# A two-layer transformer kernel: batch 1's entry, the later keys' split, the score columns and one GpSimd addition change place

## What was changed

Batch 1's input is loaded and normalised at the start, into a second input buffer; its turning and its queries' projection stand at the last expert of the first turn, in other PSUM banks; its keys' projection and both splits stand behind the turning of batch 0's maxima, and the first exponentials no longer wait for the keys' split. For every later-layer batch ScalarE rounds the keys once instead of also writing them in float32, and VectorE forms the remainder from PSUM. The turning of the key scores stands ahead of the value projection and waits for the scores alone, with the two banks exchanged. GpSimd's addition of the output bias waits for the second of the two mask steps (maskB).

```diff
-CHAIN = (("xT1", 0), ("in1", 1), ("values_in1", 1), ("turn_scores1", 1), (("ahead1", 0), 1),
-         (("ahead1", 1), 3), (("ahead1", 2), 4), (("ahead1", 3), 5), ("ranks1", 6), ("split_q1", 6),
+CHAIN = (("xT1", 0), ("in1", 1), ("turn_scores1", 1), (("ahead1", 0), 1), ("values_in1", 2),
+         (("ahead1", 1), 3), (("ahead1", 2), 4), (("ahead1", 3), 5), ("values_own1", 5), ("ranks1", 6), ("split_q1", 6),
...
                 add(("expert_turn0", e))
+                if e == EXPERTS - 1 and first:
+                    add("xTn")
...
                 add(("expert_out0", e))
+                if e == EXPERTS - 1 and first:
+                    add("queriesn")
...
-    add("negate0", ("ffn_in1", 0), "turn_maxima0", ("ffn_in1", 1), ("ffn_mul1", 0), ("ffn_in1", 2), ("ffn_mul1", 1), ("ffn_in1", 3), ("ffn_mul1", 2))
+    add("negate0", ("ffn_in1", 0), "turn_maxima0")
     if first:
-
-        add("statisticsn", "normalizen", "xTn", "inn")
-    add("splitn", ("ffn_mul1", 3))
+        add("split_qn", "keysn", "split_kn")
+    add(("ffn_in1", 1), ("ffn_mul1", 0), ("ffn_in1", 2), ("ffn_mul1", 1), ("ffn_in1", 3), ("ffn_mul1", 2))
+    if not first:
+        add("splitn")
+    add(("ffn_mul1", 3))
     add("routen")
...
-        xs = sb("xs", [P, NB, C])
+        xs = [sb(f"xs{n}", [P, NB, C]) for n in range(2)]
...
+        def entry_banks(b):
+
+            return (g_ps, u_ps) if b == 1 else (score_banks[0], score_banks[1])
...
-            return score_banks[2] if last_turn else score_banks[1]
+            return score_banks[2] if last_turn else score_banks[0]
 
         def values_bank(last_turn):
-            return y_ps[:, :] if last_turn else score_banks[0]
+            return y_ps[:, :] if last_turn else score_banks[1]
...
+            load_x(1)
...
-                        if following is not None:
+                        if following is not None and j is not None:
                             pe.wait_ge(k_split[0], at(k_split[0], following, 1))
...
             def values_in1(b, last_turn):
-                pe.wait_ge(srow_ready, at(srow_ready, b, 1))
+                pe.wait_ge(q_rounded[1], at(q_rounded[1], b, 1))
...
             def key_score_columns(b, last_turn):
                 pe.wait_ge(srow_ready, at(srow_ready, b, 1))
-                if not last_turn:
-                    pe.wait_ge(q_rounded[1], at(q_rounded[1], b, 1))
...
             def gathered_in(b):
-                pe.wait_ge(k_rounded[1], at(k_rounded[1], b, 1))
+                pe.wait_ge(k_left, at(k_left, b, 1))
...
+            def split_keys1(b):
+
+                high, middle, low = [kparts[1][:, s, :] for s in SLOT_K]
+                dve.wait_ge(k_rounded[1], at(k_rounded[1], b, 1))
+                for a, w, c in KEY_RUNS:
+                    last = nc.vector.scalar_tensor_tensor(kf[:, a:a + w], scores[0][:, c:c + w], bk1[:, 0:1], high[:, a:a + w],
+                                                          ALU.add, ALU.subtract)
+                last.then_inc(k_left, 1)
+                dve.wait_ge(k_left, at(k_left, b, 1))
+                step(b, 1, nc.vector.tensor_copy(middle, kf))
+                nc.vector.tensor_tensor(low, kf, middle, ALU.subtract).then_inc(k_split[1], 1)
+                dve.wait_ge(k_split[1], at(k_split[1], b, 1))
...
-            statistics(0, 0, xs)
-            normalize_tokens(0, 0, xs)
+            for b in range(2):
+                statistics(b, 0, xs[b])
+                normalize_tokens(b, 0, xs[b])
...
             def round_keys(b):
                 act.wait_ge(k_psum[1], at(k_psum[1], b, 1))
-                for a, w, c in ((0, 384, 0), (384, 320, 512)):
-                    nc.scalar.activation(kf[:, a:a + w], scores[0][:, c:c + w], ACT.Identity, bias=bk1[:, 0:1])
-                for a, w, c in ((0, 384, 0), (384, 320, 512)):
+                for a, w, c in KEY_RUNS:
                     last = nc.scalar.activation(kparts[1][:, SLOT_K[0], a:a + w], scores[0][:, c:c + w], ACT.Identity,
                                                 bias=bk1[:, 0:1])
...
                     elif name == "ranks1":
-                        if i is None:
-                            pool.wait_ge(srow_ready, at(srow_ready, b, 1))
+                        pool.wait_ge(maskB_ready, at(maskB_ready, b, 1))
                         pool.wait_ge(x1_ready, at(x1_ready, b, 1))
```

More of the change, by code:

```diff
@@ L97 @@
 MAXIMA0, MAXIMA1, EXPS0, EXPS1 = len(MAX_TILES0), len(MAX_TILES1), len(EXP_TILES0), len(EXP_TILES1)
-VEC_STEPS = (7, 66, 13)
+VEC_STEPS = (7, 63, 11)
 ROWS_SET = (1, 3, 13)
 ONES = float(np.full(2, 0x3F80, np.uint16).view(np.float32)[0])
-CHAIN = (("xT1", 0), ("in1", 1), ("values_in1", 1), ("turn_scores1", 1), (("ahead1", 0), 1),
[1 row of a table removed]
+CHAIN = (("xT1", 0), ("in1", 1), ("turn_scores1", 1), (("ahead1", 0), 1), ("values_in1", 2),
[1 row of a table added]
          ("picks1", 7), ("gather1", 8), ("keys_in1", 9), ("split_k1", 10), ("gathered_in1", 10),
@@ L434, in build @@
         hb_flat = [h[:, :, :].rearrange("p t c -> p (t c)") for h in hb]
-        ffn_rooms = {False: (xn[1], hf, (qval, qmag)), True: (xs, hf_last, hb_flat)}
+        ffn_rooms = {False: (xn[1], hf, (qval, qmag)), True: (xs[B % 2], hf_last, hb_flat)}
         dq = [nc.dram_tensor(f"dq{n}", [SPLITS, C, T], BF16).ap() for n in range(2)]
@@ L463, in build @@
         waited = sig("waited", 0)
+        stat_step = [sig(f"stat_step{n}", 2) for n in range(2)]
         vec_step = [sig(f"vec_step{n}", VEC_STEPS[n]) for n in range(3)]
-        x_loaded = sig("x_loaded", 16)
+        x_loaded = [sig("x_loaded_even", 16), sig("x_loaded_odd", 16)]
         var_ready = pair("var_ready", 1)
@@ L475, in build @@
         k_rounded = pair("k_rounded", 1)
+        k_left = sig("k_left", 1)
         v_ready = pair("v_ready", 1)
@@ L589, in part_tokens @@
             return slice(P * PARTS[part][0], P * PARTS[part][-1] + P)
+        KEY_RUNS = ((0, 384, 0), (384, 320, 512))
         N_FIRST, N_EXPERTS, N_WEIGHTS, N_FFN = 3, (3, 4), 10, 5
@@ L610, in load_x @@
             def load_x(b):
-                sp.dma_start(xs[:, :, :], ins["L0_attn_x"][bass.ds(b, 1)].rearrange("a (n p) c -> p (a n) c", p=P)
-                             ).then_inc(x_loaded, 16)
+                sp.dma_start(xs[b % 2][:, :, :], ins["L0_attn_x"][bass.ds(b, 1)].rearrange("a (n p) c -> p (a n) c", p=P)
+                             ).then_inc(x_loaded[b % 2], 16)
             load.n = 0
@@ L687, in turn @@
                     stack_keys1(j)
-                if n is not None:
+                if n is not None and n > 1:
                     sp.wait_ge(moe_added, at(moe_added, i, 1))
@@ L796, in project_in0, with queries_in0, keys_in0 @@
                     pe.wait_ge(exp_done[1], at(exp_done[1], j, EXPS1))
[L797 to L800, removed]
+                queries_in0(b)
+                keys_in0(b)
+            def queries_in0(b):
+                pe.wait_ge(xnT_ready[0], at(xnT_ready[0], b, 1))
+                nc.tensor.matmul(entry_banks(b)[0], wqk[0][:, 0, :], xnT[:, :], start=True, stop=True).then_inc(q_psum[0], 1)
+            def keys_in0(b):
+                nc.tensor.matmul(entry_banks(b)[1], wqk[0][:, 1, :], xnT[:, :], start=True, stop=True).then_inc(k_psum[0], 1)
             def route(b, j):
@@ L949, in key_score_columns, with ranks @@
                 pe.wait_ge(srow_ready, at(srow_ready, b, 1))
-                if not last_turn:
-                    pe.wait_ge(q_rounded[1], at(q_rounded[1], b, 1))
                 transposes([scol_bank(last_turn)[:, blk(t)] for t in range(NB)], [srow[:, blk(t)] for t in range(NB)],
                            cf("ident32"), scol_psum)
-            def ranks(b, last_turn):
+            def ranks(b):
                 pe.wait_ge(ahead_ready, at(ahead_ready, b, NB))
-                if not last_turn:
-                    pe.wait_ge(v_ready[1], at(v_ready[1], b, 1))
                 for t in range(1, NB):
@@ L966, in ranks, with gather @@
                 last.then_inc(rank_psum, 1)
-            def gather(b):
+            def gather(b, last_turn):
+                if not last_turn:
+                    pe.wait_ge(v_ready[1], at(v_ready[1], b, 1))
                 pe.wait_ge(pick_ready, at(pick_ready, b, 1))
@@ L1193, in enter @@
                 elif i is not None:
-                    pe.wait_ge(neg_copied[0], at(neg_copied[0], i, 1))
-                to_feature_major(b, 0, o_ps)
+                    pe.wait_ge(h_ready, at(h_ready, i, 2 * EXPERTS))
+                to_feature_major(b, 0, g_ps if b == 1 else o_ps)
             def turn_weights(w):
@@ L1240, in turn @@
                     elif name == "turn_out0":
+                        if first and k == 0:
+                            pe.wait_ge(k_split[0], at(k_split[0], following, 1))
                         turn_out(b, 0, k)
@@ L1251, in turn @@
                         project_in0(b, i, j)
+                    elif name == "queriesn":
+                        queries_in0(b)
```

(55 more changed lines are left out.)

## The program it belongs to

```python
xn = _layernorm(x)
x = x + _L0_attn_ref(xn, w_qkv, w_out) + _L0_ffn_ref(xn, router_w, router_b, we_gate, we_up, we_down)
xn = _layernorm(x)
x = x + _L1_attn_ref(xn, Wq, bq, Wk, bk, Wv, bv, Wo, bo, Wks, bks) + _L1_ffn_ref(xn, w_gate, w_up, w_down)
...
# later attention: which keys a query sees
key_scores = x @ Wks + bks
masked = jnp.where(causal[None], key_scores[:, None, :], -jnp.inf)
_, top_k_idx = jax.lax.top_k(masked, 64)
```

## Where the time went without the edit

| | |
|---|---|
| time, median of 3 runs | 618.28 us (615.93 to 622.73) |
| profiled execution | 619.13 us, its span 617.4 us |
| TensorE (PE) matmul busy | 523.1 us, 85% |
| VectorE (DVE) busy | 453.1 us, 73% |
| ScalarE (ACT) busy | 272.5 us, 44% |
| GpSimd (POOL) busy | 114.3 us, 19% |
| mean granted TensorE clock | 0.945 |
| chain that ended last, by engine | PE 50%, DVE 28%, issue 10%, ACT 7%, DMA 2% |

### Its profile

How to read it: one execution, slowest core, us unless ns; L and a number is a source line. 1 busy time by engine, 2 the same in 40 slices (tenths; PEclk the granted TensorE clock), 3 DMA queues, 4 the chain that set the end, 5 groups by cost and what they waited for, 6 DMA issues and landing times.

```text
span 617.4 us, 11648 instructions
## 1 busy us (share of the span) xinstructions
PE 523.1 (85%) x4469; PEld 350.9 (57%) x4469; DVE 453.1 (73%) x1150; ACT 272.5 (44%) x510; POOL 114.3 (19%) x212
## 2 busy tenths in 40 slices
PE   4898598898788979899788979899878989676797
PEld 3787234687555625677555734677645734345565
DVE  3699596787886688677878579677887475489981
ACT  4331385443134478344024459544133369332163
POOL 3620154100030046100030017210030026310000
PEclk9899688999899979899999979999989989968999
DMA  6520111014000012103300011202300000005000
GB/s 187 155 52 19 55 49 55 2 51 134 19 3 3 4 52 59 62 1 113 89 3 3 2 55 52 69 2 78 106 2 4 2 4 2 18 0 183 3 3 18
DMA packets 20518, 27.31 MB, mean 44 GB/s; under 512 B 3312, under 2 KB 19184, under 8 KB 19312
## 3 DMA queue, kind: packets, MB, share of 16 engines
q1 hardware_dynamic: 18880, 25.80, 13.8%
q10 hardware_dynamic: 1584, 0.79, 0.4%
HBM read 18.25 MB, written 7.93 MB: 42 GB/s over the span
## 4 chain that ended last, share of the span: by engine, by line
PE 50%; DVE 28%; issue 10%; ACT 7%; DMA 2%; POOL 2%; SPq 1%; ACTq 0%; DVEq 0%; POOLq 0%
DVE negm L1555 5%; PE o_ps L924 5%; PE gu_ps L831 4%; PE scores L907 4%; DVE negm L1478 4%; PE y_ps L850 3%; PE scores L1066 3%; PE scores L1049 2%; PE scores L883 2%; PE gu_ps L750 2%; ACT probs L1826 2%; PE o_ps L1095 2%; PE scores L1054 2%; PE o_ps L750 2%; DVE hb L1468 2%
## 5 line engine op out<-in xcount | busy, mean ns | idle before, releaser
L1980 POOL TENSOR_SCALAR_AFFINE_SELECT probs<-probs 128x128 f32<-128x128 f32 (+2 forms) x176 | 70.0, 406 | 136.4 <-ACT probs L1787 131.1
L1787 ACT ACTIVATE probs<-scores 128x512 f32<-128x512 f32 (+1 forms) x176 | 84.5, 576 | 18.8 <-PE scores L907 18.8
L1478 DVE TENSOR_REDUCE negm<-scores 128x1 f32<-128x512 f32 (+3 forms) x113 | 67.7, 640 | 20.8 <-PE scores L885 19.7
L1826 ACT ACTIVATE probs<-scores 128x1024 f32<-128x1024 f32 x44 | 44.7, 1024 | 74.2 <-PE scores L1070 65.2
L831 PE MATMUL gu_ps<-wgu,xnT 128*128 128x256 f32 x224 | 60.0, 394 | 1.2 <-issue 1.2
L1555 DVE TENSOR_REDUCE negm<-scores 128x4 f32<-128x768 f32 (+1 forms) x56 | 54.0, 991 | 8.5 <-PE scores L1054 7.4
L907 PE MATMUL scores<-qs,ks 99*128 99x512 bf16 (+3 forms) x256 | 50.6, 328 | 10.0 <-DVE kparts L1403 7.4
L1772 ACT ACTIVATE sg<-gu_ps 128x256 f32<-128x256 f32 x56 | 21.5, 384 | 64.9 <-PE gu_ps L831 62.0
L924 PE MATMUL o_ps<-probs,vaug 128*16 128x128 f32 (+3 forms) x512 | 48.8, 478 | 1.6 <-ACT oraw L1739 1.2
L907 PEld LDWEIGHTS scores<-qs,ks 99*128 99x128 bf16 x256 | 23.1, 102 | 39.6 <-ACT probs L1787 23.8
L1468 DVE SCALAR_TENSOR_TENSOR hb<-sg,wtok,gu_ps 128x128 f32<-128x128 f32 x112 | 33.4, 342 | 15.6 <-ACT sg L1772 14.7
(11 more groups left out here) (248 smaller groups left out, 1058.0 us busy)
## 6 DMA issues: line engine op xcount, KB each, us to landing
dq<-qparts SPq DMA_DIRECT2D x8, 384.0 KB, 2.5
dk<-kparts SPq DMA_DIRECT2D x4, 528.0 KB, 2.9
ks<-dk SPq DMA_DIRECT2D x4, 528.0 KB
dk<-kparts SPq DMA_DIRECT2D x4, 384.0 KB, 2.5
qs<-dq SPq DMA_DIRECT2D x8, 192.0 KB
qs<-dq SPq DMA_DIRECT2D x12, 128.0 KB
ks<-dk SPq DMA_DIRECT2D x8, 192.0 KB
qs<-dq SPq DMA_DIRECT2D x4, 384.0 KB
```

The source lines that it names most:

```text
L1478: nc.vector.tensor_reduce(negm[0][:, qb, heads[0]:heads[0] + k], src, AX.X, ALU.max, negate=True).then_inc(max_done[0], 1)
L1787: nc.scalar.activation(half_probs(n)[:, 0:w], score_banks[n % 4][:, 0:w], ACT.Exp, scale=SCALE).then_inc(exp_done[0], 1)
L1826: nc.scalar.activation(probs[n % RING][:, :], scores[score_tiles1(last_turn).index(("exp1", n)) % 2][:, :], ACT.Exp, scale=SCALE).then_inc ...
L1980: nc.gpsimd.affine_select(diagonal, diagonal, [[0, len(heads)], [1, P]], ALU.is_ge, 0.0, base=0, channel_multiplier=-1).then_inc(later_zer ...
```

## A guess before measuring

It took the first turn's end to be bound by one serial chain, batch 1's preparation holding up batch 0's exponentials; 6.0 + 2.1 + 0.3 = 8.4 us less gave 610 us, between 604 and 615.5.

## Measured

Run time went down by 0.63%.

| | before | with the change |
|---|---|---|
| median of 14 runs | 618.69 us (615.82 to 622.91) | 614.89 us (609.47 to 617.90) |
| ratio to before | | 0.9937, 95% interval 0.9910 to 0.9964 |
| profiled execution, its span | 619.13 us, 617.4 us | 612.48 us, 610.8 us |
| mean granted TensorE clock there | 0.945 | 0.952 |

The change makes the kernel 3.8 us faster, by its interval 2.2 to 5.6 us. The profiled execution of the changed kernel is one of its faster ones, 2.4 us under its median, so the 6.6 us between the two spans is more than the change is worth.

What follows compares the result with a forecast made beforehand.

Steps and rivals of the forecast that it cites:

- the gain forecast for the turns with two batches: In the three two-batch turns, where TensorE is mostly busy with experts: 0.7 us less per turn, 2.1 in all.
- The early entry, forecast 6.0 us: First turn, batch 0 alone: exponentials released at 68.8 by the negated maxima's store instead of starting at 74.81, 6.0 us less.
- its rival: GpSimd's addition delays three turns' expert sums, projections beside the last expert cost over 6.0 us; about 621 us, no own chance.
- The VectorE chain behind it: First turn, behind the exponentials: VectorE's router weights and quantised weights move along with the 6.0 us; no size of its own.
- the 1.00 us that ScalarE loses: Two-batch turns: ScalarE loses 1.00 us of key rounding, whose work VectorE takes over in its subtraction.
- GpSimd's addition no longer meets the normalisation: Two-batch turns: the normalisation takes 1.13 us instead of 2.05 once GpSimd's addition no longer runs beside it.
- The score columns without the wait for the rounded queries: Two-batch turns: TensorE no longer waits for the rounded queries before turning the scores, 0.37 us.
- The last turn, forecast 0.3 us: Last turn, where VectorE's own order decides: 0.3 us less.

## Looking back

### Why the prediction was wrong

It forecast 610 us, 8.4 less, within 604 to 615.5, and 0.60 for faster by over 1%. The kernel became 3.8 us faster, 0.6%: the direction held and the time is within the range, but the gain is less than half of the forecast. The main cause of the measured outcome is batch 1's early entry: alone it took 614.27 us against 619.48, 5.2 us less by the medians and 6.9 by the estimated ratio of 0.9888 (3.3 to 10.5 us), and in every profile that has it batch 0's first-layer result comes 76.2 to 77.0 us behind the first maximum of batch 0's scores instead of 82.7 and 83.5. The step that failed is the gain forecast for the turns with two batches: in the stretches where it was to come, from each first-layer result to the next expert sum, the other three parts lose 0.86 us in place of gaining 2.1. Alone they took 620.63 us against 619.48 (ratio 1.0023, 0.9990 to 1.0057), so their time shows no gain, and by itself no loss.

- **The early entry, forecast 6.0 us: the size was right, by two errors that nearly cancel.** From the first maximum to the exponentials the profiles show 6.45 us saved (45.26 to 38.81). The prediction added 3.14 us to the end of the three issues of the maxima's transfer, at 68.8. But the 3.14 us of one turn later begin with the start of the last issue, which took 1.85 us there. In this turn it takes 0.58, the whole transfer lands 2.19 us after that start, and so 1.6 us after the issues' end. And the prediction laid the turning and the projection beside the last expert at no price: the early entry delays the maxima by 1.29 us (31.90 to 33.19 from the first to their split), of which the projection of the queries is 0.86, shown by moving it behind the last score tile. The first error makes the forecast 1.5 us too late, the second 1.3 us too early. The prediction named this cost only in its rival, and there at more than 6 us.
- **The VectorE chain behind it moves along: right.** The router's weights and the quantised weights follow as before, and the first layer's result of batch 0 keeps the gain: 6.5 us (82.66 to 76.17 behind the first maximum).
- **The two-batch turns, forecast 2.1 us shorter: this is the step that failed.** From each first-layer result to the next expert sum they became 0.86 us longer in all (124.73 to 125.59), 0.82 of it in the first of the three, and the sign is wrong. Of the rest of these turns nothing is shown, as it differs by up to 3.8 us between profiles. The largest term is the keys' split: with ScalarE's copy of the keys put back the stretch takes 124.15, so the new split costs 1.44 us. The prediction counted the 1.00 us that ScalarE loses as a gain, but ScalarE was 44% busy and its end mattered only because it freed the PSUM banks. VectorE frees them now, later, as its subtraction stands behind an expert's product in its order: TensorE's wait there grew from 0.4 to 1.67 us a turn.
- **GpSimd's addition no longer meets the normalisation: the mechanism was right, its price was left out.** Normalising takes 1.12 instead of 2.05 us. But the addition of 1.26 us now stands between the second mask and the expert sum, which starts 0.6 us later after the mask. (The prediction's rival named this delay, though it put the addition behind the first mask.) With the addition put back the stretch is 0.22 us longer, so that is all the move is worth in three turns: a loss of 0.45 us in the first and a gain of a third of a microsecond in each of the other two. The Trainium skill, page "SBUF — State Buffer", section "SBUF: two separate sides", says that VectorE and GpSimd share one port pair as an exclusive lock, not as shared bandwidth. The trace agrees in kind: beside the addition the first of the four normalising instructions takes 1.29 us, until the addition ends, and the others 0.33.
- **The score columns without the wait for the rounded queries (0.37 us): hardly a gain.** About 0.33 us in three turns is left for it once the other two are taken off, if the parts add up; it was not run alone. In the first two-batch turn the ranks' matmuls start 0.85 us sooner after the first-layer result (18.05 instead of 18.90 us), but VectorE copies the ranks only 0.28 us sooner (21.45 instead of 21.73), behind the values' addition and the queries' split in its order.
- **The last turn, forecast 0.3 us: not seen.** The last mask starts 34.68 us after the last first-layer result instead of 35.32, but in two other profiles with the same code there it is at 35.31 and 35.35, so this is no gain of the change's. The first score tile waits for the keys' transfer and starts 36.51 us after that result instead of 36.07; with the early entry alone, whose last turn is that of the kernel before, it is 36.65.

The stretches add up to 6.5 us saved (5.7 to 7.4, whichever two profiles are compared) and 0.9 lost, 5.6 us net, at the edge of the interval of 2.2 to 5.6 us. What is missing towards the median of 3.8 us is not settled. It may lie in the stretches that differ by 2 to 3.5 us between profiles with the same code there, among them the one from the last masks to the output (42.9 to 46.3 us over all eight profiles). That tail goes by the clock granted to TensorE at its start: 42.9 and 43.4 us where it was 1.00, 45.0 to 46.3 where it was 0.80 or less. Whether the new keys' split brings the lower clock was tried and is not shown: with the old split in the last turn alone the clock fell all the same and the tail took 45.26 us, against 45.51 with the change.

### What to carry to other kernels

Work that moves off an engine with time to spare need not gain anything: ask who frees the buffer afterwards, and where in that engine's order the freeing stands. A serial entry between two stages of one batch is worth moving even at the price of a small delay where it lands, and it is worth trying where its engine already waits: behind the last score tile and not beside the last expert the queries' projection delayed the maxima by 0.86 us less. When single executions scatter by more than the effect, measure the stretch between two fixed instructions, and look at the granted clock in it: from each first-layer result to the expert sum it repeated within 0.03 us at a clock of 1.00, and where the clock differed, as behind the last masks, the same code differed by 2 us.

### What the runs showed of the hardware

The granted clock of TensorE in one and the same stretch differs between executions. Rows of the windows behind the last mask, for the kernel before, the change and the other three parts alone (stretch, us, busy time of PE, PEld, DVE, ACT and POOL with counts, granted clock, DMA share, GB/s):

```profile
574.60:579.60 5.00, 4.42 (x34) 2.62 (x32) 4.87 (x6) 0.00 (x0) 0.00 (x0) 1.00 0.00 0
```

```profile
565.30:570.30 5.00, 4.61 (x34) 3.56 (x33) 3.58 (x4) 0.00 (x0) 0.00 (x0) 0.74 0.00 0
```

```profile
576.40:581.40 5.00, 5.00 (x32) 3.90 (x30) 2.84 (x3) 0.00 (x0) 0.00 (x0) 0.58 0.00 0
```

All three begin 3 us after VectorE starts the last mask, and VectorE gets 4.87, 3.58 and 2.84 us of maxima to do in the same 5 us. A mask's matmul of 512 columns took 0.38 us before and 0.63 us in the other two: the clock's levels of 2.4 and 1.2 GHz. In each of them TensorE had first been idle for the keys or the mask: 0.79 us before, 1.86 with the change, 1.58 with the other three parts alone. But this idle time alone does not decide: with the keys' split as before it was 1.27 us and the clock stayed at 1.00, and with GpSimd's addition as before it was 1.20 us and the clock in the like stretch was 0.55. The Trainium skill, page "TensorE: Matmul & The Clock Gate", section "What's actually happening", ties the clock to how busy the engine has been recently. The order of these idle times neither bears that out nor speaks against it, as they are only the last part of what the engine did before.

The first score tile of batch 0 also starts at different times with the same code ahead of it: its maximum is taken at 27.90 and 28.18 us in two profiles of kernels with the early entry, at 31.66 to 31.85 in four others. Without it, it was 29.55 and 32.03. The keys and queries for it are being transferred shortly before. In the two profiles at 27.90 and 28.18 the granted clock was 1.00 over the first 27.9 us, in the other six 0.94. Whether the clock sets the start was not tried.
